# Single-sequence routing from 24 on, earlier fills, and low weight halves by TensorE

## What was changed

Batches of the sequences from 24 on: the pair 26, 27 becomes two single ones. The fills are issued once the counts are known (`s_base`) and no longer after GpSimd's last send (`s_sends`, which is removed). The low halves of `w1` are no longer VectorE's subtractions after the tables: TensorE adds `ident` times the fp32 weights and `-ident` times the high half in PSUM, and ScalarE copies the sum out. Three experts follow step 37, three step 38 and two step 39 (B is 32).

```diff
-BATCHES = [4, 4, 4, 4, 3, 3, 2, 2, 2, 1, 1, 1, 1]
+BATCHES = [4, 4, 4, 4, 3, 3, 2, 2, 1, 1, 1, 1, 1, 1]
...
+LOWS = {B + 5: [0, 1, 2], B + 6: [3, 4, 5], B + 7: [6, 7]}
...
 (sync)
             ends = [sync.value_load(base_i[0:1, e:e + 1], min_val=0, max_val=E * REGION * TILE) for e in range(E // 2)]
-            sync.wait_ge(s_sends, 1)
             for row in ends:
...
 (scalar)
+            def low(e):
+
+                act.wait_ge(s_low, e + 1)
+                nc.scalar.copy(kept["w1"][:, e, 1, :], ps_s[:, e % 2]).then_inc(s_w1lo, 1)
...
                 if s == B + 4:
                     for e in range(E):
                         high(e)
+                for e in LOWS.get(s, []):
+                    low(e)
 
             act.wait_ge(s_base, 1)
             ends = [act.value_load(base_i[0:1, e:e + 1], min_val=0, max_val=E * REGION * TILE) for e in range(E // 2, E)]
-            act.wait_ge(s_sends, 1)
...
 (vector)
+                nc.vector.tensor_scalar(minus[:, :], ident[:, :], -1.0, None, ALU.mult).then_inc(s_minus, 1)
...
-            def low(e):
-
-                dve.wait_ge(s_w1hi, e + 1)
-                nc.vector.tensor_tensor(kept["w1"][:, e, 1, :], kept["w1_f"][:, e, :], kept["w1"][:, e, 0, :].bitcast(fp32), ALU.subtract)
...
                     tables()
-                    low(0)
-                    low(1)
                     segments()
-                    low(2)
-                    low(3)
                     slots()
-                    for e in range(4, E):
-                        low(e)
...
 (tensor)
+            def low(e):
+
+                pe.wait_ge(s_w1hi, e + 1)
+                if e == 0:
+                    pe.wait_ge(s_e, 12 * B)
+                    pe.wait_ge(s_minus, 1)
+                if e >= 2:
+                    pe.wait_ge(s_w1lo, e - 1)
+                nc.tensor.matmul(ps_s[:, e % 2], ident[:, :], kept["w1_f"][:, e, :], start=True, stop=False)
+                nc.tensor.matmul(ps_s[:, e % 2], minus[:, :], kept["w1"][:, e, 0, :], start=False, stop=True).then_inc(s_low, 1)
...
                 step(Count(s))
+                for e in LOWS.get(s, []):
+                    low(e)
                 if s == LAST[-1] + ROUTE_LAG:
```

More of the change, by code:

```diff
@@ L266, in layers @@
         pos = sb("b_pos", [P, NPOS, TOPK, NMAX], u32)
-        sent_mark = sb("b_sent_mark", [P, 1])
         pay = kept["pay"]
@@ L279, in layers @@
         pads = sb("r_pads", [P, SUB, ROW])
+        minus = sb("r_minus", [P, P], f32r)
         base_i = sb("r_base_i", [P, E], i32)
@@ L399, in layers @@
         s_sent, s_pad = kept["s_sent"], kept["s_pad"]
-        s_sends = sem("b_sends")
+        s_low = sem("r_low")
+        s_w1lo = sem("r_w1lo")
         s_zero = sem("r_zero")
@@ L407, in layers @@
         s_laste = sem("r_laste")
+        s_minus = sem("r_minuses")
         s_segs = sem("r_segs")
@@ L679, in _ @@
                     clear()
-            nc.gpsimd.memset(sent_mark[:, :], 0.0).then_inc(s_sends, 1)
         @block.scalar
```

## The computation

```python
h = layernorm(x + o, g1, b1)
probs = jax.nn.softmax(h @ wg, axis=-1)
topv, topi = jax.lax.top_k(probs, K)
topv = topv / topv.sum(-1, keepdims=True)
w = (topv[..., None] * jax.nn.one_hot(topi, E, dtype=h.dtype)).sum(-2)
h1 = jax.nn.gelu(jnp.einsum('bsd,edf->ebsf', h, w1) + bb1[:, None, None, :])
y = jnp.einsum('ebsf,efd->ebsd', h1, w2) + bb2[:, None, None, :]
moe = jnp.einsum('ebsd,bse->bsd', y, w)
return layernorm(h + moe, g2, b2)
```

## Where the time went without the edit

| | us |
|---|---|
| median of 3 runs | 996.93 (995.04 to 998.5) |
| time of the profiled execution | 997.2 |
| its span in the profile | 995.4 |
| TensorE busy | 867.0 (87%) |
| VectorE busy | 807.0 (81%) |
| ScalarE busy | 718.4 (72%) |
| GpSimd busy | 608.0 (61%) |
| TensorE busy from 680 to 720 us | 7.63 |
| VectorE busy from 680 to 720 us | 22.75 |
| GpSimd busy from 680 to 720 us | 23.02 |

### One profiled run, no edit

One profiled execution on the slowest core, in us unless ns is written; L12 is line 12 of the kernel. 1 busy time (PEld: TensorE's weight loads), 2 busy tenths in 40 slices (PEclk: granted clock), 3 DMA queues, 4 the chain that ended last, 5 costly groups with the idle time before them and its releaser, 6 DMA issues. The chain is left out here.

```text
span 995.4 us, 25593 instructions
## 1 busy us (share of the span) xinstructions
PE 867.0 (87%) x7430; PEld 709.8 (71%) x7463; DVE 807.0 (81%) x2275; ACT 718.4 (72%) x1759; POOL 608.0 (61%) x815
## 2 busy tenths in 40 slices
PE   2469999999999999999999998983199999999980
PEld 1347777776776776777777676652199999999980
DVE  2559898899999999999998987867458878878884
ACT  4666888888887887887878655563067678888882
POOL 9101344446676676776867867577435577788783
PEclk9568999999999999999999999986589999999995
DMA  2045354453454454454344355406335643454532
GB/s 58 26 98 139 93 153 101 114 120 98 120 144 105 115 142 111 118 149 106 105 129 130 104 143 138 131 24 150 82 95 155 182 116 98 137 161 129 153 95 74
DMA packets 137383, 115.51 MB, mean 116 GB/s; under 512 B 17680, under 2 KB 125844, under 8 KB 137248
## 3 DMA queue, kind: packets, MB, share of 16 engines
q1 hardware_dynamic: 128032, 96.42, 37.5%
q0 software_dynamic: 8640, 16.93, 5.3%
q10 hardware_dynamic: 576, 0.53, 0.2%
HBM read 61.12 MB, written 52.58 MB: 114 GB/s over the span
## 5 line engine op out<-in xcount | busy, mean ns | idle before, releaser
L604 POOL TENSOR_SCALAR_AFFINE_SELECT b_PT<-b_PT 128x256 f32<-128x256 f32 (+1 forms) x384 | 193.9, 520 | 181.2 <-ACT b_PT L801 177.8
L1124 DVE TENSOR_REDUCE b_m_neg<-b_ps_m 128x2 f32<-128x512 f32 (+1 forms) x384 | 256.4, 680 | 38.4 <-PE b_ps_m L1551 20.5
L801 ACT ACTIVATE b_PT<-b_ps_s 128x512 f32<-128x512 f32 x384 | 224.1, 598 | 56.6 <-PE b_ps_s L1527 27.7
L1961 POOL DMA_INDIRECT results<-e_Y,e_X x142 | 157.5, 1109 | 79.4 <-DVE e_Y L2051 48.0
L644 POOL DMA_INDIRECT slots<-c_pay,b_pos x128 | 131.0, 1024 | 42.2 <-issue 30.6
L2012 ACT ACTIVATE e_h<-e_ps,e_bb 128x256 f32<-128x256 f32 x284 | 111.9, 474 | 55.2 <-PE e_ps L2149 54.1
L2157 PE MATMUL e_ps_y<-c_w,e_h 128*128 x1136 | 139.9, 277 | 0.0
L2157 PEld LDWEIGHTS e_ps_y<-c_w,e_h 128*128 128x128 f32 x1136 | 133.9, 194 | 0.0
L1551 PE MATMUL b_ps_m<-c_QK 128*128 128x256 f32 x512 | 120.4, 324 | 0.0
L1530 PE MATMUL b_ps_s<-c_QK 128*128 128x512 f32 x256 | 117.6, 469 | 0.9 <-ACT b_PT L801 0.8
L1544 PE MATMUL b_ps_m<-c_QK 128*128 128x128 f32 x512 | 97.5, 315 | 4.3 <-DMA c_QK<-qk_scr 4.3
(11 more groups left out here) (230 smaller groups left out, 2112.2 us busy)
## 6 DMA issues: line engine op xcount, KB each, us to landing
c_QK<-qk_scr SPq DMA_DIRECT2D x128, 192.0 KB
qk_scr<-b_qk_hi SPq DMA_DIRECT2D x64, 256.0 KB, 2.7
e_X<-slots SPq DMA_DIRECT2D x71, 130.0 KB
qk_scr<-b_qk_lo SPq DMA_DIRECT2D x32, 256.0 KB, 2.9
f_G<-results SPq DMA_DIRECT2D x30, 256.0 KB, 3.8
a_X<-in_L_attn_x_dram SPq DMA_DIRECT2D x16, 256.0 KB, 6.4
x<-a_X SPq DMA_DIRECT2D x16, 256.0 KB, 3.2
b_X<-x SPq DMA_DIRECT2D x32, 128.0 KB
```

The costliest lines, as they stand in the source:

```text
L604: nc.gpsimd.affine_select(out=tri, in_=tri, compare_op=ALU.is_ge, fill=0.0, base=0, pattern=[[0, tri.shape[1]], [1, P]], channel_multiplie ...
L801: nc.scalar.activation(PT[:, g % 2, q % 3], ps_s[:, q % 2], ACT.Exp, scale=HD ** -0.5).then_inc(s_e, 1)
L1124: nc.vector.tensor_reduce(out, scores, AX.X, ALU.max, negate=True).then_inc(s_red, 1)
L1961: nc.gpsimd.indirect_dma_start(dram["results"][:, :], bass.IndirectOffsetOnAxis(X[:, j % NB_X, u, D:D + 1].bitcast(u32), 0), Y[:, n, u, :] ...
```

## Timing with the edit

New time over old: 1.0026, so close to no change.

The changed kernel takes 999.07 us (median of 20 runs, 995.95 to 1004.21) against 996.29 us before (20 runs, 992.43 to 998.54). The ratio is 1.0026 with a 95% interval of 1.0015 to 1.0038: about 2.6 us slower. The profiled execution took 998.89 us, its span is 997.2 us.

A forecast was written before the change was run, and what follows sets the result against it. GpSimd's sends were taken to bound the stretch from last routing to first expert tile, TensorE the rest; removed waits against added products left a net gain of 3 to 4 us of 997, predicting 993.3 us, range 989 to 998.

The forecast's parts named there:

- the queue of sends that ran ahead of the last sequences: GpSimd before the first tile: removed by sending 26 a step sooner, so the last sequence's send directly follows its routing; unsized.
- TensorE's products for the low halves: Added on the last routing chain: 2.2 us a pair at clock 0.50; three pairs hold the next logits back 5 to 6.5 us.
- forecast of 703 to 706 us for the last positions: End of the last routing: last positions come at 703 to 706 instead of 698.4.
- a way to 999 us: Products at half clock, TensorE and ScalarE alternating in both steps: positions near 710, sends end 715; slower by over 0.3%: 0.13.
- the fills' wait for the sends: Between last send and first tile: removing the wait takes away some 5 us.
- VectorE's hold on the sends: GpSimd's sends beside VectorE's subtractions for w1's low halves: removing these takes away some 2.7 us of slowed sends.

## Review

### Why the prediction was wrong

The forecast was 993.3 us, 3 to 4 us faster; measured was a kernel 2.6 us slower (ratio 1.0026, 1.0015 to 1.0038).

**The main cause: sending sequence 26 a step sooner puts its four sends ahead of and between GpSimd's masks of the last sequence.** The prediction took the earlier send for a pure gain: it would clear the queue of sends that ran ahead of the last sequences. That step failed. In the step into which the sends move, GpSimd still masks the attention scores of sequence 31, TensorE's last attention products wait for the masks, and all later routing waits for the attention. With the change 13.7 us pass from the last send of the step before to the last mask, 10.6 us before; the positions of sequence 29, the third from the end, come 2.9 us later. The new batches alone, put into the kernel before, made it slower by nearly the same ratio, 1.0028 (1.0013 to 1.0042). And in the changed kernel, with nothing moved but those four sends behind the masks, the ratio was 0.9975 (0.9952 to 0.9998), 2.5 us faster than before. That interval does not overlap the one of the change as it was. So a gain near the forecast one was there (0.2 to 4.8 us by the interval); the order on GpSimd took it and more. It came on another path than forecast: the last send ended at 707.53, not near 710, and the first tile was requested at 715.38, not near 713.

That the order is the cause is shown by this; how it reaches the routing is shown in part. Some 2 us of the longer stretch to the last mask go with the sends (12.8 against 10.6 to 10.9 us at a granted clock of 0.81 to 0.83), 0.9 us come with a lower clock (0.74). And with the products of the low halves left out and the order as changed, the stretch was only 11.0 us, at a clock of 0.94, yet the positions of sequence 29 were just as late (692.60 against 692.51). So the late mask is not the only way; the rest stays open.

**The queue of sends was also a stock.** As long as ready sends lay in it, a delay of the routing cost little at the end: with sequences 26 and 27 routed as a pair and the rest of the change kept, the last positions came 3.8 us later than before, and the last send ended 0.3 us sooner, as VectorE no longer slowed any send. From 672 to 722 us GpSimd waits 9.3 us in all for positions with the change, 3.7 us with the pair and 1.3 us before.

**TensorE's products for the low halves: the mechanism was right for the first three pairs, and the size nearly so.** The prediction said 2.2 us for a pair at half clock, and that three pairs ahead of each of the two last routing steps hold the next one back by 5 to 6.5 us. The timeline of the changed kernel, two pairs at the lower clock and two at the full one:

```profile
691.38 2.04 PE L1660 MATMUL b_ps_s<-c_w_f,ident 128*128 128x512 f32 x2
...
693.65 1.91 PE L1660 MATMUL b_ps_s<-c_w_f,ident 128*128 128x512 f32 x2
...
700.98 1.02 PE L1660 MATMUL b_ps_s<-c_w_f,ident 128*128 128x512 f32 x2
...
702.06 1.02 PE L1660 MATMUL b_ps_s<-c_w_f,ident 128*128 128x512 f32 x2
```

The first two starts are 2.27 us apart, the other two 1.08 us, and the granted clock is 0.63 from 690 to 700 us and 1.00 from 700 to 710. So only the first three pairs were slow. They put the positions of sequence 30 back by 4.2 us; the next three held back nothing, with 3.94 us from the positions of 30 to those of 31 and 3.93 before. With all the products left out and ScalarE's copies kept, the ratio was 0.9994 instead of 1.0026, so they too cost about 3 us once the stock of sends was gone. The forecast of 703 to 706 us for the last positions met the measured 705.55 by luck: 4.2 us come from the products and 2.9 us from the delay ahead of them, which it did not know. The prediction also named a way to 999 us, with the products at half clock in both steps. The time agrees, but by luck too: the clock rose, and the last positions came at 705.55 rather than near 710 and the last send ended at 711.92 rather than at 715.

**From the last send to the first tile the prediction was wrong by 4 us.** It let the first tile be requested some 3 us after the last send; measured were 7.1 us (711.92 to 718.99). This is the larger part of the 6.0 us by which the request came later than the forecast 713; the other 1.9 us are the end of the last send, 711.92 instead of near 710. Of the 8.0 us from the last send to the request in the kernel before, the prediction put some 5 us down to the fills' wait for the sends. But the next block also waits for a drain with which GpSimd ends the routing block, in the kernel before hidden under the landing of the fills. The row of the kernel before and that of the changed one (count, duration in ns, start):

```profile
L203 POOLq DRAIN  x1: 13098/13098/13098, 700.3 to 700.3; - x1
```

```profile
L204 POOLq DRAIN  x1: 10119/10119/10119, 707.4 to 707.4; - x1
```

They end at 713.4 and 717.5, 4.5 and 5.6 us after the last send; in every kernel with early fills the first tile was requested 1.4 to 1.5 us after the drain's end. So the early fills could not be worth 5 us: put into the kernel before by themselves, they gave 2.3 us (ratio 0.9977, 0.9963 to 0.9991).

**VectorE's hold on the sends was read rightly.** The send of 3.08 us is gone with the subtractions, and it is there in both experiments that kept them; with two more of 1.3 to 1.4 us beside it the slowed sends had cost 2.9 us, where the prediction said 2.7. The Trainium skill, "SBUF — State Buffer", section "Who interferes with whom", says that a VectorE instruction with two inputs in SBUF contends with a GpSimd instruction that reads SBUF; the trace agrees so far as a send took up to 3.08 us beside the subtractions, whose inputs are both in SBUF, and 0.97 us without them; that the reads are what collides was not tested. The end of the hold brought little here, since GpSimd then waited for positions instead.

### What to carry to other kernels

Work that is moved ahead in an engine's instruction stream goes ahead of something: list what stands behind it there and who waits for that, before the move is counted as a gain. A queue of ready work in front of a bound engine is slack that hides delays of its supplier; when it is removed, every later delay shows at the end. Where a transfer is taken off the path, look for what it was hiding, and read the end of a block from the drain rows, not from the last issue.

### What the runs showed of the hardware

GpSimd's drain at the end of the block lasts 4.5 to 4.6 us beyond the last send where the fills are issued behind that send (the kernel before, the fills held, the new batches alone) or are all issued 5 us ahead of its end (the early fills alone), and 5.3 to 6.4 us in the four kernels where the fills begin ahead of the last send and go on until 1.0 us ahead of its end or beyond it. In the latter the last send itself lands in 4.0 to 5.2 us instead of 2.3 us. The Trainium skill, "Trainium Kernel Development and Optimization", section "Key Constraints", says that transfers issued from the queues of SyncE, ScalarE and GpSimd all run on the same 16 DMA engines and interleave; the trace agrees with 4.4 us against 2.3 us for the last send.

The products raised TensorE's clock themselves: busy 7.75 of 10 us from 690 to 700 instead of 1.47, and the granted clock is 1.00 in the next 10 us, the upper of the two levels; with the products left out it is 0.50 in both stretches. It was of no use to the experts: with no work from 710 to 720 the clock fell again, to 0.56 in that stretch, and from 720 to 740 us it is 0.80, about as before (0.82).
